# Norms of keys and queries by token: square sums as the stationary operand, and the work of five engines put in a new order

## The chip, the cores and the metric

One Trainium2 chip, all eight cores. Each core runs the same program on its own data; no core sends anything to another. The time is the device time in microseconds (us) of the slowest core. The profile is one execution on that chip, read on its slowest core, core 3. Engines: PE (TensorE; PEld is its weight load), DVE (VectorE), ACT (ScalarE), POOL (GpSimd), SP (SyncE, which issues all DMAs here).

## The reference

```
x = x + 0.5 * ffn_stack(layernorm(x), W...)      # 6 layers
x = x + single_head_attention(layernorm(x))
x = x + 0.5 * ffn_stack(layernorm(x), W...)      # the same 6 layers again

# one layer of the stack (16 heads of 64, window 32, x is [512, 128]):
q, k, v = split(shift_tokens(x) @ Wqkv)
q = q / max(|q|, 1e-12) * q_scale ;  k = k / max(|k|, 1e-12) * k_scale   # norms per token and head
q = rotary(q) ;  k = rotary_inverse_scale(k)
out = softmax(mask(q @ k_window.T * 8)) @ v_window          # 32 queries x 64 keys
x = out @ Wo + x
x = (a * gelu(gate)) @ W2 + b2 + x,  a, gate = split(layernorm(shift_tokens(x)) @ W1 + b1)
```

The change touches only how `1/|q|` and `1/|k|` are computed and applied. The arithmetic is float32.

## The kernel before

**Tiling.** Activations lie with features on the 128 partitions and tokens along the free dimension. A core runs the stack of six layers twice: the front stack on 512 tokens, the rear stack on the tokens that its half of the sequence needs. `plan()` makes 24 steps, two for each layer: in front each has 256 tokens; in the rear the first has 224 (256 in the first layer) and the second 128. So 18 steps have two token tiles of 128 (`TL` = 2) and 6 have one. A step has four **units**, one for each group of four heads (`GH` = 4): 96 units, 72 of two tiles and 24 of one. Names with a unit index `w` count units over both stacks.

**One unit.** PE projects keys and queries (`keys`, `queries`, fp32r, six matmuls each, into banks `pk`, `pq`). ACT squares both (`square_keys`, `square_queries`, L856). PE sums the squares over the 32 rows of each head (`lengths`, through the helper `sum_to_rows`, L449): the stationary operand is `head_sel` (128x32), the moving operand 64 columns of squares (32 in a one-tile step), the outputs go to the four 32-row strips of `pL`. DVE clamps (`clamp_lengths`, L1160), ACT takes Ln and Exp as a first guess of the root (`guess_lengths`, L880, L883), DVE makes one Newton step of three instructions (`root_lengths`, L1014, L1017, L1019), all on 128 columns (64 in a one-tile step), and transposes the queries' part for use by token (`queries_by_token`, L1177). PE spreads the keys' part to the 32 rows of each head (`spread_keys`, helper `spread`, L439: four matmuls with the 128x128 selector `row_sel` as stationary operand). Meanwhile DVE multiplies keys and queries with the rotary tables (`key_products`, `query_products`, L1115) and POOL adds the two terms (`rotate_keys` L1344, `rotate_queries` L1351). DVE multiplies the rotated keys by the spread norms (`normalise_keys`, L1140), SP lays them into `khat` by four DMAs (`lay_keys`, L384), and PE computes scores (`scores`, mask L562, 32x64-tiled matmuls L573). DVE takes the maxima and subtracts them, POOL scales by the queries' norms (`scale_scores`, L1329), ACT takes the exponentials (`exponentials`, L874), DVE sums rows (`sum_rows`, L1071, L1074), POOL normalises (`normalise_probs`, L1336), DVE transposes (L1083), ACT and DVE place the blocks into `band` (`place_own` L834 and L1151, `place_past` L845 to L850), PE multiplies with V (`heads`, L593, L598) and with Wo (`project_heads`, L611).

**One step** ends with the feed-forward part: `residual`, `centre`, `variance`, `spread_rstd`, `affine`, `gates` and `ups` (L653), `hide`, `down` (L680), `finish`; ACT then makes the next input but one (`next_input`, L785 to L794). `split_weights` (ACT and POOL, L1315) prepares later weights, `some_values` projects V, `save_values` (ACT, L811) copies the heads' output.

**Order.** Each engine runs one list written by hand (`body`), once for each step `n`, with units relative to `u = 4n`; an engine works through its list strictly in order, and semaphores tie the lists together. The feed-forward part of step n-2 runs between the units of later steps. All five lists are such that a unit is at a different stage on each engine.

Of the kernel before, what the change touches and what calls it, by code (L numbers as in the profile page):

```python
# [22 lines left out]
ALU = mybir.AluOpType  # L23
# [4 lines left out]
P = 128  # L28
# [26 lines left out]
KEY_SET = GH * 16  # L55
GELU_TABLES = "gelu_and_others"
# [98 lines left out]
def macaron(nc, x_t, w_qk, w_v, w_o, w_1, w_2, vec, rot, rot2, mask, ident, a_w, sel, spread_sel, roles, out):  # L155
    with ExitStack() as ctx:
# [3 lines left out]
        def sem(name):  # L160
# [36 lines left out]
        norm2 = sb("norm2", [P, 2, CTL * WIN])  # L197
        log_norm2 = sb("log_norm2", [P, 2, CTL * WIN])
        newton = sb("newton", [P, 2, 2, CTL * WIN])
        inv_rows = sb("inv_rows", [P, 2, CTL * WIN])  # L200
        inv_q = sb("inv_q", [P, 2, CTL, WIN])
# [35 lines left out]
        pL = psum[:, 7, 0:2 * CTL * WIN]  # L237
        guess = psum[:, 7, 2 * CTL * WIN:4 * CTL * WIN].rearrange("p (a s) -> p a s", a=2)
# [5 lines left out]
        p_ksp = halves(7)[:, 1, :]  # L244
# [16 lines left out]
        summed, clamped, logged, guessed, rooted, q_turned = (  # L261
            sem(s) for s in ("summed", "clamped", "logged", "guessed", "rooted", "q_turned"))
        newtoned, ln_newtoned = sem("newtoned"), sem("ln_newtoned")
        spread_k, k_norm, keys_set = sem("spread_k"), sem("k_norm"), sem("keys_set")
# [72 lines left out]
        def _(sp):  # L337
# [68 lines left out]
            def body(n, u, unit, step):  # L406

                unit(lay_keys, u - 5)
                step(next_rotary, n - 2)
                unit(load_parts, u - 6)  # L410
                unit(keep_past_keys, u - 2)
                unit(keep_past_keys, u - 1)
                unit(load_parts, u - 3)
                unit(lay_keys, u - 4)
                unit(keep_past_keys, u)
                unit(keep_past_keys, u - 3)
                unit(lay_keys, u - 3)
                unit(lay_keys, u - 2)
                unit(load_parts, u - 5)
# [9 lines left out]
        def _(pe):  # L429
# [107 lines left out]
            def lengths(w):  # L537

                pe.wait_ge(squared, 2 * w + 2)

                need(pe, clamped, w)
                need(pe, k_norm, w)
                tl = TL[w // GROUPS]
# [5 lines left out]
            def spread_keys(w):  # L549

                pe.wait_ge(rooted, w + 1)
                need(pe, k_norm, w)
                spread(inv_rows[:, 1, :], p_ksp, lambda q: with_window(w // GROUPS, q)).then_inc(spread_k, 1)
# [130 lines left out]
            def body(n, u, unit, step):  # L684

                unit(heads, u - 4)
                step(spread_rstd, n - 2)
                unit(lengths, u - 1)
                unit(scores, u - 2)
                step(gates, n - 2)  # L690
                step(ups, n - 2)
                step(down, n - 2)
                unit(spread_keys, u - 1)
                unit(project_heads, u - 4)
# [4 lines left out]
                unit(lengths, u)  # L699
                unit(scores, u - 1)  # L700
                unit(some_values, u, 1)
                unit(spread_keys, u)
                unit(keys, u + 1)
                unit(queries, u + 1)
                unit(heads, u - 2)
                unit(lengths, u + 1)
                unit(project_heads, u - 3)
                unit(keys, u + 2)
                unit(scores, u)
                unit(spread_keys, u + 1)  # L710
                unit(queries, u + 2)
                unit(some_values, u + 1, 0)
                unit(project_heads, u - 2)
                unit(heads, u - 1)
                unit(lengths, u + 2)
                unit(some_values, u + 1, 1)
                unit(project_heads, u - 1)
                unit(scores, u + 1)
                step(centre, n - 1)
                unit(spread_keys, u + 2)  # L720
                unit(keys, u + 3)
                step(variance, n - 1)
                unit(queries, u + 3)
# [17 lines left out]
        def _(act):  # L741
# [116 lines left out]
            def square_keys(w):  # L858

                act.wait_ge(k_proj, w + 1)  # L860
                need(act, summed, w)
                square(w, pk, 1)

            def square_queries(w):

                act.wait_ge(q_proj, w + 1)
                need(act, summed, w)
                square(w, pq, 0)

            def exponentials(w):  # L870
# [3 lines left out]
                run(probs[:, 0:used, :], probs[:, 0:used, :], ACT.Exp, scale=QK_SCALE * ROOT_UP).then_inc(expd, 1)  # L874

            def guess_lengths(w):

                act.wait_ge(clamped, w + 1)
                used = TL[w // GROUPS] * WIN
                run(log_norm2[:, :, 0:used], norm2[:, :, 0:used], ACT.Ln, scale=ROOT_UP ** 2).then_inc(logged, 1)  # L880
                act.wait_ge(logged, w + 1)
                need(act, rooted, w)
                run(guess[:, :, 0:used], log_norm2[:, :, 0:used], ACT.Exp, scale=-0.5).then_inc(guessed, 1)  # L883
# [42 lines left out]
            def body(n, u, unit, step):  # L926

                unit(save_values, u - 4)
                unit(guess_lengths, u - 1)
                step(affine, n - 2)  # L930
                step(gates, n - 2)
                unit(place_own, u - 3)
                step(next_input, n)
                unit(place_past, u - 3)
                unit(exponentials, u - 2)
# [534 lines left out]
```

## Time and profile before

| | |
|---|---|
| median of 3 runs | 1051.88 us (1048.24 to 1053.08) |
| the profiled execution's own time | 1049.13 us |
| its span on core 3, the slowest | 1047.3 us |
| spans of the eight cores | 1038.1 to 1047.3 us |
| mean granted clock of TensorE on core 3 | 0.939 of full speed |
| busy share of the span: PE, DVE, ACT, POOL | 85%, 72%, 70%, 46% |
| instructions of PE, DVE, ACT, POOL | 13808, 1861, 1744, 463 |

A busy share is an average over the whole span, which also holds the start, the single-head attention in the middle and the end. The views used below are the page itself, busy time of each engine by stretch, sums of waits, timelines of one engine, and groups of instructions by line and shape. The stretches are whole steps, from one step's first `gates` matmul (L653) to the next one's. A float32 matmul appears as two instructions, a pair of weight load and matmul each, an fp32r one as one.

### The profile page before, as it was taken

To read this page: it belongs to the slowest core of one execution; us is meant where nothing else is said; L and a number is where in the kernel's file an instruction comes from. 1 tells how busy PE (TensorE), PEld (TensorE's weight loads), DVE (VectorE), ACT (ScalarE), POOL (GpSimd) and SP (SyncE) were. 2 spreads that over 40 slices of the span, in tenths; PEclk is the share of its full clock that TensorE was granted. 3 is DMA by queue.
4 is the path that set the end of the run, shared out by engine and by line. 5 is a ranking of instruction groups with operands and counts; after the bars stand their busy time and mean duration, and the time that the engine had idled before them with its cause. 6 is when DMAs were issued, how large, how long until landed. Compare 5 with 4: busy or idle time off the path is not lost.

```text
span 1047.3 us, 35793 instructions; the slowest of 8 cores (1038.1 to 1047.3 us)
## 1 busy us (share of the span) xinstructions
PE 891.7 (85%) x13808; PEld 721.9 (69%) x13808; DVE 759.2 (72%) x1861; ACT 734.9 (70%) x1744; POOL 483.3 (46%) x463
## 2 busy tenths in 40 slices
PE   2789989999999999999767689898888998999985
PEld 1677767777777777777644467777777776777774
DVE  2688878888888888888524486786886876867861
ACT  2468768878788787777633257787778876777763
POOL 4355536446546556545400154555544544554420
PEclk9889999999999999999868689999999999989995
DMA  8131132123113113213400013231131131131100
GB/s 248 24 100 43 49 94 56 46 69 82 39 44 99 53 42 97 60 32 100 144 0 1 8 36 85 56 97 43 41 101 51 39 91 52 40 103 42 40 14 10
DMA packets 71639, 64.68 MB, mean 62 GB/s; under 512 B 33584, under 2 KB 59952, under 8 KB 71216
## 3 DMA queue, kind: packets, MB, share of 16 engines
q1 hardware_dynamic: 71472, 62.40, 21.4%
q8 instruction: 112, 1.84, 0.8%
q14 instruction: 55, 0.45, 0.2%
HBM read 37.67 MB, written 0.18 MB: 36 GB/s over the span
## 4 chain that ended last, share of the span: by engine, by line
PE 32%; ACT 20%; DVE 16%; issue 15%; DMA 8%; SPq 5%; POOL 3%; DVEq 0%; ACTq 0%; POOLq 0%
DMA khat<-k_normed 7%; ACT band L850 5%; PE psum L653 5%; PE psum L439 5%; SPq L384 4%; ACT band L834 4%; PE psum L573 3%; PE psum L449 3%; DVE q_terms L1115 3%; PE psum L598 3%; PE psum L680 3%; DVE row_sum L1071 2%; ACT squares L856 2%; PE psum L499 1%; ACT probs L874 1%
## 5 line engine op out<-in xcount | busy, mean ns | idle before, releaser
L1329 POOL TENSOR_TENSOR probs<-probs,inv_q 128x512 f32<-128x512 f32 (+1 forms) x96 | 91.0, 948 | 209.7 <-DVE probs L1105 209.7
L1336 POOL TENSOR_TENSOR probs<-probs,inv_sum 128x512 f32<-128x512 f32 (+1 forms) x96 | 89.8, 936 | 182.9 <-DVE inv_sum L1074 182.9
L1351 POOL TENSOR_TENSOR q_rotated<-q_terms 128x512 f32<-128x512 f32 (+2 forms) x96 | 106.8, 1113 | 110.0 <-DVE q_terms L1115 109.3
L834 ACT ACTIVATE band<-probs_t 32x256 f32<-32x256 f32 (+1 forms) x288 | 109.3, 380 | 45.3 <-DVE probs_t L1083 41.2
L499 PE MATMUL psum<-xs,wqk_split 128*128 128x256 f32 (+2 forms) x384 | 123.8, 322 | 18.1 <-POOL wv_split L1315 11.9
L1115 DVE SCALAR_TENSOR_TENSOR k_terms<-psum,vecs,rotary 128x512 f32<-128x512 f32 (+2 forms) x192 | 118.6, 659 | 19.4 <-ACT squares L856 19.3
L573 PE MATMUL psum<-khat,q_rotated 64*32 64x128 f32 x5216 | 102.5, 281 | 35.3 <-DMA khat<-k_normed 31.6
L439 PEld LDWEIGHTS psum<-inv_rows,row_sel 128*128 128x128 f32 x768 | 97.4, 195 | 33.5 <-DVE inv_rows L1019 29.8
L502 PE MATMUL psum<-xs,wqk_split 128*128 128x256 f32 (+2 forms) x384 | 113.3, 295 | 6.3 <-DVE xs L1035 6.3
L1115 DVE SCALAR_TENSOR_TENSOR q_terms<-psum,vecs,rotary 128x512 f32<-128x512 f32 (+2 forms) x192 | 118.0, 656 | 0.7 <-ACT squares L856 0.4
L856 ACT ACTIVATE squares<-psum 128x512 f32<-128x512 f32 (+2 forms) x192 | 96.4, 523 | 31.1 <-PE psum L502 29.9
L439 PE MATMUL psum<-inv_rows,row_sel 128*128 128x64 f32 (+1 forms) x768 | 103.2, 278 | 16.3 <-DVE inv_rows L1019 16.3
L573 PEld LDWEIGHTS psum<-khat,q_rotated 64*32 64x32 f32 x5216 | 76.2, 108 | 55.1 <-issue 39.6
L1344 POOL TENSOR_TENSOR k_rotated<-k_terms 128x512 f32<-128x512 f32 (+2 forms) x96 | 106.4, 1108 | 16.5 <-DVE k_terms L1115 15.7
L850 ACT ACTIVATE band<-probs_t 32x256 f32<-32x256 f32 (+1 forms) x288 | 109.5, 380 | 3.4
L598 PE MATMUL psum<-band,V 128*64 128x128 f32 (+2 forms) x1344 | 109.2, 297 | 2.8 <-ACT band L850 0.4
L500 PE MATMUL psum<-xs,wqk_split 128*128 128x256 f32 (+2 forms) x384 | 111.2, 290 | 0.0
L611 PE MATMUL psum<-heads_out,wo 128*128 128x256 f32 (+2 forms) x384 | 97.9, 382 | 3.3 <-ACT heads_out L811 3.3
L880 ACT ACTIVATE log_norm<-norm 128x128 f32<-128x128 f32 (+1 forms) x96 | 28.4, 296 | 97.0 <-DVE norm L1160 95.5
L499 PEld LDWEIGHTS psum<-xs,wqk_split 128*128 128x128 f32 x384 | 77.5, 202 | 26.6 <-issue 24.3
L598 PEld LDWEIGHTS psum<-band,V 128*64 128x64 f32 x1344 | 80.8, 141 | 15.5 <-ACT band L850 7.9
L1071 DVE TENSOR_REDUCE row_sum<-probs 128x8 f32<-128x512 f32 (+1 forms) x96 | 59.2, 616 | 35.5 <-ACT probs L874 34.9
(134 smaller groups left out, 1978.5 us busy)
## 6 DMA issues: line engine op xcount, KB each, us to landing
khat<-k_normed SPq DMA_DIRECT2D x208, 64.0 KB, 2.0
wqk<-w_qk_dram SPq DMA_DIRECT2D x48, 256.0 KB, 3.5
wv<-w_v_dram SPq DMA_DIRECT2D x12, 512.0 KB, 5.2
wo<-w_o_dram SPq DMA_DIRECT2D x12, 512.0 KB, 5.0
khat<-k_normed SPq DMA_DIRECT2D x80, 56.0 KB, 2.0
rotary<-rot_dram SPq DMA_DIRECT2D x2, 2048.0 KB, 10.8
w<-w_dram SPq DMA_DIRECT2D x12, 341.0 KB, 3.7
khat<-khat SPq DMA_DIRECT2D x48, 64.0 KB, 2.6
```

Source lines behind the costliest of these rows:

```text
L439: last = mm(by_window[:, 0:tiles_of(q), q, :], row_sel[:, q, :], rows[:, 0:tiles_of(q) * WIN], start=True, stop=True)
L499: mm(out, high, xs[:, 0, 0:TOK[n]], start=True, stop=False)
L500: mm(out, low, xs[:, 0, 0:TOK[n]], start=False, stop=False)
L502: last = mm(out, high, xs[:, 1, 0:TOK[n]], start=False, stop=True)
L573: last = mm(bank.rearrange("p (i j s) -> p i j s", i=2, s=2 * WIN)[:, :, j, :], q_rotated[rows, w % 2, ab, WIN * i:WIN * (i + 1)], khat[ro ...
L598: last = mm(p_heads[rows_out[hh], pair, P * j:P * j + wide], V[:, m % 3, j, feats[hh]], band[:, j, 2 * pair + hh, 0:wide], start=(j == 0 a ...
L834: last = run(band[rows, 0:nj, :, WIN * q:WIN * (q + 1)].rearrange("p j h t -> p h j t"), by_head(w)[rows, :, 0:nj, 1, :], ACT.Copy)
L850: last = run(band[WIN * (q - 1):WIN * q, 0:nj, :, WIN * q:WIN * (q + 1)].rearrange("p j h t -> p h j t"), by_head(w)[rows, :, 0:nj, 0, :], ...
L856: run(squares[:, qk, :, 0:TOK[w // GROUPS]], bank[:, :, 0:TOK[w // GROUPS]], ACT.Square).then_inc(squared, 1)
L1115: last = v.scalar_tensor_tensor(out=dst[:, half::2, 0:TOK[n]], in0=src[:, half, 0:TOK[n]].unsqueeze(1).to_broadcast([P, 2, TOK[n]]), scala ...
L1344: tt(k_rotated[:, :, 0:t], k_terms[:, 0::2, 0:t], k_terms[:, 1::2, 0:t], ALU.add).then_inc(k_rot, 1)
L1351: tt(q_rotated[:, w % 2, :, 0:t], q_terms[:, 0::2, 0:t], q_terms[:, 1::2, 0:t], ALU.add).then_inc(q_rot, 1)
```

## The change

`lengths`: POOL first adds the squares of the two halves of the head dimension (`add_key_squares`, `add_query_squares`, new, one instruction each on 128 x tokens). The sum, `square_sums`, is then the **stationary** operand, 128 tokens wide, and four columns of `head_sel` are the moving one: one matmul for each tile and for keys and queries. The result lies by token: 128 partitions x 16 columns (two kinds, two tiles, four heads), 8 in a one-tile step. Clamp, Ln, Exp and Newton work on that. The queries' part is ready for `scale_scores` as it is, so `queries_by_token` goes. `spread_keys` takes for each tile and head one matmul whose stationary operand is that head's column broadcast to 32 columns, whose moving operand is `identity`, and whose output is the 32-row strip of the head. `exponentials` takes another power of `ROOT_UP`, since `row_sel` no longer multiplies it in. The guess is written over `pL`.

```diff
-                pe.wait_ge(squared, 2 * w + 2)
-                need(pe, clamped, w)
+                n = w // GROUPS
                 need(pe, k_norm, w)
-                for qk in range(2):
-                    last = sum_to_rows(pL[:, qk * CTL * WIN:(qk * CTL + tl) * WIN], head_sel[:],
-                                       [squares[:, qk, half, :] for half in range(2)], tl)
+                for a in range(2):
+                    pe.wait_ge(sq_added, 2 * w + 1 + a)
+                    for j in range(TL[n]):
+                        m = rows_in(n, j)
+                        last = mm(pL[0:m, 1 - a, j, :], square_sums[:, 1 - a, P * j:P * j + m], head_sel[:, 0:GH],
+                                  start=True, stop=True)
                 last.then_inc(summed, 1)
 
             def spread_keys(w):
                 pe.wait_ge(rooted, w + 1)
-                need(pe, k_norm, w)
-                spread(inv_rows[:, 1, :], p_ksp, lambda q: with_window(w // GROUPS, q)).then_inc(spread_k, 1)
+                for j in range(TL[n]):
+                    m = rows_in(n, j)
+                    for h in range(GH):
+                        last = mm(p_ksp[HALF * h:HALF * (h + 1), P * j:P * j + m],
+                                  inv_norm[0:m, w % 2, 1, j, h:h + 1].to_broadcast([m, HALF]), identity[0:m, 0:m],
+                                  start=True, stop=True, skip_group_check=True)
+                last.then_inc(spread_k, 1)
...
             def square_keys(w):            # ACT; square_queries the same
-                need(act, summed, w)
+                need(act, sq_added, 2 * w)
...
+            def add_squares(w, qk):        # POOL
+                t = TOK[w // GROUPS]
+                need(pool, summed, w)
+                tt(square_sums[:, qk, 0:t], squares[:, qk, 0, 0:t], squares[:, qk, 1, 0:t], ALU.add).then_inc(sq_added, 1)
...
             def scale_scores(w):
-                pool.wait_ge(q_turned, w + 1)
+                pool.wait_ge(rooted, w + 1)
```

The lists of all engines are written anew. Below, a to d are the four units of one step, A to D those of the step after it, and names in angle brackets are the feed-forward work of the first of the two. The lists are printed once round; "own" and "past" are `place_own` and `place_past`, V is `some_values`.

```
PE before: keys A, queries A, V, heads b, lengths A, scores d, V, spread A, keys B, queries B, heads c,
           lengths B, project b, keys C, scores A, spread B, queries C, V, project c, heads d, lengths C, V,
           project d, scores B, <centre>, spread C, keys D, <variance>, queries D, heads A, <spread_rstd>,
           lengths D, scores C, <gates, ups, down>, spread D, project A
PE after:  keys A, queries A, V, heads b, lengths A, keys B, scores d, spread A, queries B, V, heads c,
           lengths B, keys C, project b, scores A, spread B, queries C, project c, heads d, V, project d,
           lengths C, <centre>, scores B, spread C, <variance>, V, keys D, queries D, <spread_rstd>, heads A,
           lengths D, <gates, ups>, scores C, <down>, project A, spread D
POOL after: add keys A, add queries A, rotate keys A, split, add keys B, rotate queries A, scale d,
           add queries B, rotate keys B, normalise d, split, add keys C, scale A, add queries C,
           rotate queries B, normalise A, rotate keys C, rotate queries C, scale B, add keys D, add queries D,
           split, normalise B, split, rotate queries D, rotate keys D, scale C, normalise C
ACT after the gelus: guess D, save A, own B, next_input, exponentials C, past B, square keys,
           square queries, V ...   (before: own B, next_input, past B, exponentials C, square keys, ...)
DVE after, from hide on: <hide>, clamp D, maxima C, subtract C, <finish>, root D, low_input, normalise keys D,
           sum rows C ...   (before: clamp D, root D, maxima C, <hide>, subtract C, <finish>, normalise keys D, low_input,
           ..., sum rows C)
SP: the same DMAs; three of a step's four keep_past_keys stand ahead of lay_keys D
```

## Rows read from the trace of the kernel before

**Rows 1.** The page: busy time of each engine, and the granted clock in 40 slices.

```profile
PE 891.7 (85%) x13808; PEld 721.9 (69%) x13808; DVE 759.2 (72%) x1861; ACT 734.9 (70%) x1744; POOL 483.3 (46%) x463
...
PEclk9889999999999999999868689999999999989995
```

**Rows 2.** Windows: stretch, its length, busy (x) of PE, PEld, DVE, ACT, POOL; clock.

```profile
343.10:382.93 39.83, 37.37 (x627) 30.26 (x627) 33.93 (x76) 32.18 (x74) 22.33 (x20) 1.00 0.17 44
...
868.55:912.00 43.45, 37.86 (x580) 31.51 (x580) 33.60 (x86) 32.53 (x83) 19.28 (x20) 0.97 0.13 35
912.00:940.94 28.94, 26.60 (x462) 22.37 (x462) 20.13 (x64) 21.18 (x59) 14.23 (x18) 0.91 0.34 103
```

**Rows 3.** Chain of waits' totals, 343.1 to 504.46 us: us, times, longest.

```profile
POOL probs L1336 <- DVE inv_sum L1074: 31.4, 12, 4.1
...
PEld psum L439 <- DVE inv_rows L1019: 6.0, 8, 0.9
...
PEld psum L449 <- ACT squares L856: 2.8, 6, 0.6
```

**Rows 4.** Timeline of PE, a step of two tiles: start, us, line.

```profile
353.64 0.69 PE L449 MATMUL psum<-squares,head_sel 128*32 128x64 f32 x32
354.26 0.39 PE L562 MATMUL psum<-mask,identity 128*128 128x256 bf16 x2
354.58 1.16 PE L573 MATMUL psum<-khat,q_rotated 64*32 64x128 f32 x64
355.67 0.50 PE L533 MATMUL psum<-wv_split,xs 128*128 128x512 f32 x1
...
357.11 1.10 PE L439 MATMUL psum<-inv_rows,row_sel 128*128 128x64 f32 x8 [0.47 <-DVE inv_rows L1019]
358.02 0.36 PE L499 MATMUL psum<-xs,wqk_split 128*128 128x256 f32 x1
...
360.00 0.69 PE L598 MATMUL psum<-band,V 128*64 128x160 f32 x8
360.52 0.26 PE L593 MATMUL psum<-band_past,V 128*64 128x32 f32 x4
```

**Rows 5.** Timeline of PE, a step of one tile (914 us) and L631.

```profile
914.85 0.49 PE L449 MATMUL psum<-squares,head_sel 128*32 128x32 f32 x32
915.27 0.39 PE L562 MATMUL psum<-mask,identity 128*128 128x256 bf16 x2
...
932.22 0.28 PE L631 MATMUL psum<-edge,centre_w 128*128 128x1 f32 x2
932.44 1.08 PE L439 MATMUL psum<-inv_rows,row_sel 128*128 128x32 f32 x8
```

**Rows 6.** Groups by line and shape, whole span: busy us, mean ns.

```profile
L880 ACT ACTIVATE log_norm<-norm 128x128 f32<-128x128 f32 x72 | 22.4, 310 | 74.4 <-DVE norm L1160 72.9
...
L1019 DVE SCALAR_TENSOR_TENSOR inv_rows<-newton,psum 128x128 f32<-128x128 f32 x72 | 20.7, 287 | 2.5
...
L1344 POOL TENSOR_TENSOR k_rotated<-k_terms 128x256 f32<-128x256 f32 x24 | 17.5, 727 | 3.1 <-DVE k_terms L1115 3.0
L1177 DVE STREAM_TRANSPOSE inv_q<-inv_rows 128x64 f32<-128x64 f32 x72 | 16.9, 234 | 0.6
...
L1019 DVE SCALAR_TENSOR_TENSOR inv_rows<-newton,psum 128x64 f32<-128x64 f32 x24 | 5.3, 220 | 0.8
```

**Rows 7.** Timeline of ACT from the FFN's end to a unit's squares.

```profile
346.80 1.27 ACT L834 ACTIVATE band<-probs_t 32x256 f32<-32x256 f32 x3
...
351.04 0.63 ACT L874 ACTIVATE probs<-probs 128x512 f32<-128x512 f32 x1
351.58 1.07 ACT L856 ACTIVATE squares<-psum 128x512 f32<-128x512 f32 x2
```

**Rows 8.** Timeline of POOL: the normalisation in the same stretch.

```profile
352.71 1.04 POOL L1336 TENSOR_TENSOR probs<-probs,inv_sum 128x512 f32<-128x512 f32 x1 [3.98 <-DVE inv_sum L1074]
```

**Rows 9.** One line, L1151 on DVE: min, median and max ns.

```profile
L1151 DVE COPY band<-probs_t x96: 193/271/708, 53.3 to 1027.8; 32x256 f32<-32x256 f32 x72, 32x128 f32<-32x128 f32 x24
```

More of the change, by code:

```diff
@@ L236, in macaron @@
         pS = psum[:, 2:4, 0:2 * CTL * 2 * WIN]
[L237 to L238 removed]
+        pL = psum[:, 7, 0:NORMS].rearrange("p (a j h) -> p a j h", a=2, h=GH)
+        p_ksp = halves(7)[:, 1, :]
         pV = psum[:, 4, :]
@@ L684, in body @@
             def body(n, u, unit, step):
+                unit(lengths, u - 4)
+                unit(keys, u - 3)
+                unit(scores, u - 5)
+                unit(spread_keys, u - 4)
+                unit(queries, u - 3)
+                unit(some_values, u - 4, 1)
+                unit(heads, u - 6)
+                unit(lengths, u - 3)
+                unit(keys, u - 2)
+                unit(project_heads, u - 7)
+                unit(scores, u - 4)
+                unit(spread_keys, u - 3)
+                unit(queries, u - 2)
+                unit(project_heads, u - 6)
+                unit(heads, u - 5)
+                unit(some_values, u - 3, 0)
+                unit(project_heads, u - 5)
+                unit(lengths, u - 2)
+                step(centre, n - 2)
+                unit(scores, u - 3)
+                unit(spread_keys, u - 2)
+                step(variance, n - 2)
+                unit(some_values, u - 3, 1)
+                unit(keys, u - 1)
+                unit(queries, u - 1)
+                step(spread_rstd, n - 2)
                 unit(heads, u - 4)
-                step(spread_rstd, n - 2)
                 unit(lengths, u - 1)
-                unit(scores, u - 2)
                 step(gates, n - 2)
                 step(ups, n - 2)
+                unit(scores, u - 2)
                 step(down, n - 2)
+                unit(project_heads, u - 4)
                 unit(spread_keys, u - 1)
-                unit(project_heads, u - 4)
                 unit(keys, u)
@@ L698, in body @@
                 unit(heads, u - 3)
[L699 to L723, printed above, removed]
             layer_norm(0)
@@ new lines, in body @@
+                unit(maxima, u)
+                unit(normalise_keys, u + 1)
+                unit(subtract_max, u)
+                unit(key_products, u + 2)
+                unit(sum_rows, u)
+                step(residual, n - 1)
+                unit(query_products, u + 2)
+                unit(clamp_lengths, u + 2)
+                unit(transpose_probs, u)
+                unit(root_lengths, u + 2)
+                unit(maxima, u + 1)
+                unit(place_own, u)
+                unit(subtract_max, u + 1)
@@ L1276, in _ @@
+                step(root_variances, n - 1)
+                unit(normalise_keys, u + 2)
+                unit(sum_rows, u + 1)
+                step(scale_by_rstd, n - 1)
+                unit(query_products, u + 3)
             layer_norm(0)
```

236 lines of the change are left out of this document (112 added, 124 removed).

## The prediction

> **What bounds the kernel now.** I read the page first: PE is busy for 85% of the span, DVE for 72%, ACT for 70%, POOL for 46% [rows 1]. An average over a span with a start, a middle and an end says little, so I went to the stretches of single steps next. A front step takes 39.83 us, and in it PE is busy for 37.37, DVE for 33.93, ACT for 32.18, POOL for 22.33 [rows 2]. That is a step whose PE stands still for 2.5 us. DVE and ACT are six and eight microseconds short of full, but their instructions are short and each hands over to another engine, so they are nearly as tight as PE: a microsecond taken off PE alone need not come out at the end. In a rear step of two tiles PE stands still for 43.45 - 37.86 = 5.6 us, in one of one tile for 28.94 - 26.60 = 2.3 us. TensorE's granted clock is full in the front steps and 0.91 to 0.97 in the rear ones shown. Third, the waits over four front steps: PE's weight load waits 6.0 us for DVE's Newton step (1.5 us a step) and 2.8 us for ACT's squares ahead of `lengths`; POOL waits 31.4 us for the row sums alone, so it has room [rows 3]. The reader is to see that the path runs round all engines, with PE the fullest member.
>
> **PE, `lengths`.** Before, 32 instructions in four column strips take from 353.64 to 354.26, 0.62 us, in a two-tile unit [rows 4], and 0.42 us (914.85 to 915.27) in a one-tile unit [rows 5]. After, there are 4 matmuls (8 instructions), each with 128 columns of weights and 4 moving columns. No row has that; the nearest is L631 with one moving column and the same weights: two instructions in 932.44 - 932.22 = 0.22 us, 0.11 each [rows 5], the same 0.11 that L439 with 64 moving columns takes (8 from 357.11 to 358.02) [rows 4]. So the load of the weights sets the pace, and the new `lengths` costs 8 x 0.11 = 0.89 us: **+0.27**. Bounds: 0.02 each as in L449 (0.16 us) if small ones could run ahead; 1.5 us if each load stood alone. I take 0.89. One tile: 4 x 0.11 = 0.44, no change.
>
> A rule speaks against this edit. The Trainium skill, TensorEngine Tiling (Array Packing), section "Performance Considerations", advises for a small moving side to swap it with the stationary one and to tile by columns. The kernel before does just that and the change undoes it; the two prices, 0.62 and 0.89 us, agree with the rule. By the rule alone the change would cost 72 x 0.27 = 19 us.
>
> **PE, `spread_keys`.** Before: 8 instructions, 0.91 us, also with one tile (1.08 us to the last one's end there, 1.10 in a two-tile step) [rows 4, 5]. After: 16 instructions of 128 moving columns (8 with one tile) in four column strips. Rows near it: L598 in two strips takes 0.52 / 8 = 0.065 us for 160 columns (360.00 to 360.52), which for four strips and 128 columns is 0.065 x 0.8 / 2 = 0.026; L573 has weights 32 wide and the same 128 columns in eight tiles, 64 in 1.09 us, 0.017 each, so 0.034 for half as many tiles [rows 4]. I take 0.027, nearer L598 which like the new one uses all rows: 0.43 us, **-0.48**; one tile 0.22, **-0.69**. Lower bound 0.017 x 16 = 0.27. Upper bound: the two halves of a matmul, next to each other on one strip, follow each other without any overlap, 16 x 0.11 = 1.76, +0.85. L573's adjacent halves also share a tile and overlap with others, so I hold to the first.
>
> PE's sum: -0.21 a two-tile unit, -0.67 (0.02 more for `lengths`, 0.69 less) a one-tile unit; 0.84 and 2.7 us a step.
>
> **DVE.** The step from 128 to 64 columns takes a Newton instruction from 287 to 220 ns [rows 6], 1.05 ns a column, so 16 columns would take about 170 and 8 about 160. Four instructions (clamp and three of Newton) save 4 x 0.117 = 0.47, and the transpose L1177 saves 0.23: 0.70 us a two-tile unit, 2.8 us of a step's 33.93. One tile: 4 x 0.06 + 0.2 = 0.44 a unit.
>
> **ACT.** Ln on 128 columns takes 310 ns [rows 6]; by DVE's slope two instructions lose 0.12 us or a little less each, about 0.2 a unit, 0.8 a step.
>
> **POOL.** Two additions a unit. The row nearest is the rotation of a one-tile unit, 128x256 in 727 ns, also two inputs and an add [rows 6]; so 2 x 0.73 = 1.46 us a two-tile unit, half of it for a one-tile unit as a lower bound. A step's POOL goes from 22.3 to 28.2 us of 39.8. It is hidden in sum. But each addition now stands between the squares and `lengths`, and POOL works in order.
>
> **The new orders.** The lists keep the depth; they change neighbours. Where a unit's first `lengths` comes: before, ACT's exponentials end at 351.67 and the squares at 352.65 [rows 7], POOL normalises from 352.71 to 353.75 [rows 8], PE starts `lengths` at 353.64 [rows 4]. The new list puts that normalisation ahead of both additions. Left as it is, the additions would end at 353.75 + 1.46 = 355.2 and PE would stand 1.6 us, with keys B, scores d and `spread_keys` A behind it, and ACT's guess behind those. But the exponentials also move ahead of `place_past`, which holds at least three placements like those at 346.80 (1.27 us) [rows 7]. Then POOL is free by about 352.5, the additions end near 354.0, and the stall is some 0.3 us. At other units more PE work lies ahead of `lengths`, or as little (C has V and a projection more, B has V alone, D the heads alone). For D the squares come last in ACT's list, after both placements: there I expect up to a microsecond. Against it: `keys` B now runs between `lengths` A and `spread_keys` A and scores C between `ups` and `down`, so the 1.5 us of waiting for Newton should mostly go. At the end of the feed-forward part ACT now does guess and copy of a unit ahead of the next input, some 0.8 us later; DVE does `maxima` and `subtract` ahead of `finish`. That takes back about 0.5. SP's queue holds the same DMAs; the copies of past keys move ahead of laying D, whose scores are most of a step's front away.
>
> **Sum.** For a two-tile step: PE -0.84; waits for Newton -1.0 of 1.5, with DVE's relief the reason; additions and squares late +0.6; later input +0.5: **-0.8** (between -2.3, where PE's 0.84 and the whole 1.5 come out, and +1). For a one-tile step half of PE's 2.7 comes out, **-1.3**, since its DVE, ACT and placements shrink little. 18 x 0.8 + 6 x 1.3 = 22 us. The profiled execution took 1049.1 us by itself (span 1047.3), 2.8 below the median of 1051.9. So 1027 beside it, and against the median **1030**; I give 1029.
>
> **Rivals.** (A) The forecast, 1012 to 1045: 0.50. (B) Both reliefs arrive in full: 18 x 2.3 + 6 x 2.7 = 58 us, 990 to 1012. For it: DVE's 2.8 us a step are more than PE's. Against it: ACT loses only 0.8 of 32. 0.13. (C) Nothing shows at the end, because ACT's placements hold the heads and the loop is as long as before: within 0.5% (5 us, about what a measurement of this kernel can tell from no change), 0.14. (D) The other side: POOL's additions are late. If a 1.3 us rotation or split stands ahead of the last addition in two units of four, PE loses 2 x 1.27 = 2.5 us a step there; less the 0.8 gained, +1.7 a step, 18 x 1.7 = 31: 1057 to 1085. It decides from 0.8 us of lateness a step on. For it: `square_keys` now waits on the additions too and D's squares come late. Against it: POOL's waits of rows 3. 0.15. (E) The halves of the tiled spread don't overlap: (0.85 + 0.27) x 72 = 81 us if all of it lies on the path, 1070 to 1130: 0.05. (F) POOL and DVE block each other. L1151 takes 271 ns in the median and up to 708 [rows 9], so 0.44 us is what one hit costs; one for each unit makes 42 us, less the 22: about 1072. Against it: the median says that most are not hit today. 0.03. The Trainium skill, SBUF — State Buffer, says that an operation with two SBUF inputs on DVE and one on GpSimd exclude each other for a whole instruction; these maxima agree with that.
>
> **Numbers.** Faster by over 0.5%: A and B, 0.63. Same: C, 0.14. Slower: D, E, F, 0.23. The range of 8 in 10 takes A and C whole, B to its middle and the near part of D: 1000 to 1066. A's own range is 1012 to 1045.
>
> **What would show it.** In the changed profile: `lengths` at 0.11 us an instruction; the spread's 16 in 0.4 to 0.5 us (1.7 says E); clamp and Newton near 170 ns; the additions near 730 ns (POOL near 58% busy); PE's wait for the Newton line below 1 us a step; a front step of 39 us. PE's wait ahead of `lengths`, now released by POOL, is the measure of D: above 2 us a step I am wrong. Wrong too if ACT, in the new order, becomes what PE's heads wait for by more than a microsecond a step.

## The result, and the profile of the changed kernel

The changed kernel takes 1017.7 us in the median (1015.1 to 1024.7), the kernel before 1052.5 on the same chip: a ratio of 0.969, interval 0.966 to 0.973. It is 35 us faster, where 23 were forecast; the time lies in the range. What was forecast of PE did not come, and more came from its waits than was forecast. In some executions of every kernel the cores of one die run some per cent longer at a lower clock; all ratios here leave these executions out, and one kernel below has too few others for a ratio.

**PE did not get less to do.** First the page of the changed kernel: busy times and granted clock.

```profile
PE 892.1 (88%) x11984; PEld 712.4 (70%) x11984; DVE 713.6 (70%) x1765; ACT 725.0 (71%) x1744; POOL 599.4 (59%) x655
...
PEclk9999999999999999999669898978999969989995
```

PE is busy for 892.1 us against 891.7 [rows 1], in a span 32 us shorter. The clock is full all through the front stack, as before, and lower in the rear.

Next, two front steps of each kernel on core 3, before and after (length, busy PE, PEld, DVE, ACT, POOL, clock). A pair is the better unit, as the two steps of a layer differ.

```profile
302.68:382.86 80.18, 74.23 (x1241) 60.06 (x1237) 67.28 (x150) 64.62 (x147) 44.18 (x38) 1.00 0.24 65
```

```profile
319.53:396.12 76.59, 73.98 (x1109) 59.33 (x1109) 63.18 (x143) 63.96 (x147) 55.16 (x55) 1.00 0.25 68
```

The pair takes 76.59 us instead of 80.18. PE's busy time is the same (73.98 and 74.23), DVE's is 4.1 us less, POOL's 11 more. The front step, as the mean over ten, is 38.20 us on core 3 and 38.18 on core 5; before it was 40.73 and 40.27 (core 3 had one step of 43.98). Over all eight cores it is 38.2 and was 40.4.

What the two rebuilt stages cost, from the timeline of PE in the changed kernel (start, us, line):

```profile
334.75 0.64 PE L556 MATMUL psum<-identity,inv_norm 128*32 128x128 f32 x16
335.32 0.39 PE L499 MATMUL psum<-xs,wqk_split 128*128 128x256 f32 x1
...
338.41 1.05 PE L545 MATMUL psum<-head_sel,square_sums 128*128 128x4 f32 x8
339.33 0.36 PE L499 MATMUL psum<-xs,wqk_split 128*128 128x256 f32 x1
```

The spread takes 335.32 - 334.75 = 0.57 us (forecast 0.43), `lengths` 339.33 - 338.41 = 0.92 here. The mean over the eight units of the pair is 0.55 for the spread and 1.01 for `lengths` (forecast 0.89), and 0.87 and 0.62 before. So the sum for PE is +0.39 - 0.32 = **+0.07 us a unit**, where -0.21 was forecast.

The small operations, groups by line and shape (busy us, mean ns):

```profile
L1324 POOL TENSOR_TENSOR square_sums<-squares 128x256 f32<-128x256 f32 x104 | 76.0, 739 | 105.1 <-ACT squares L862 104.9
...
L887 ACT ACTIVATE log_norm<-norm 128x16 f32<-128x16 f32 x72 | 15.6, 216 | 64.7 <-DVE norm L1166 63.5
...
L1179 DVE SCALAR_TENSOR_TENSOR inv_norm<-newton,psum 128x16 f32<-128x16 f32 x72 | 12.3, 171 | 2.5
L1166 DVE TENSOR_SCALAR norm<-psum 128x16 f32<-128x16 f32 x72 | 11.8, 164 | 10.0 <-PE psum L545 9.8
...
L1021 DVE SCALAR_TENSOR_TENSOR newton<-norm,psum 128x16 f32<-128x16 f32 x72 | 10.4, 144 | 1.6 <-ACT psum L890 1.0
```

They are as forecast: 164, 144, 171 and 171 ns (L1024 takes 171 too) for about 170, 739 ns for 730, 216 for Ln on ACT for "about 0.1 less".

**What went is PE's waiting.** Waits over four front steps of the changed kernel:

```profile
POOL probs L1350 <- DVE inv_sum L1080: 13.9, 8, 2.8
...
POOL square_sums L1324 <- ACT squares L862: 9.4, 6, 2.3
...
PEld psum L556 <- DVE inv_norm L1179: 4.0, 10, 0.6
...
PE psum L556 <- DVE inv_norm L1179: 0.8, 4, 0.2
...
PE psum L545 <- POOL square_sums L1324: 0.3, 2, 0.2
```

PE's weight load waits 4.0 us for the Newton step instead of 6.0 [rows 3], and for the matmul itself 0.8 us are left. For POOL's additions PE waits 0.3 us in four steps: forecast was 0.6 a step. The timeline of PE prints the idle time ahead of each group; added up over a pair of steps it is 5.73 us before and 2.27 after, that is 1.7 us a step less, and the groups between them fill 74.46 and 74.32 us. Half of the 3.5 us that went lay at the two rebuilt stages (1.2 ahead of `spread_keys`, 0.55 ahead of `lengths`); most of the rest lay ahead of `variance` (1.14, waiting for ACT), `down` (0.69) and the heads (0.46).

**The rear stack gave little on the slowest cores.** From the eleventh front step's `gates` to the last one, core 3 takes 534.9 us before and 534.3 after, core 5 536.9 and 531.9, core 2 533.4 and 521.8. A rear step, as the mean of ten, is 2.0 us shorter on core 0 and 0.3 on core 5, 0.9 (35.71 to 34.78) over all cores. The clock granted over the rear steps differs. Cores 0, 5 and 7 before, then cores 0 and 5 after:

```profile
657.00:1011.00 354.00, 316.26 (x5196) 264.96 (x5197) 270.18 (x758) 271.04 (x699) 171.19 (x186) 0.97 0.22 58
...
657.00:1011.00 354.00, 311.76 (x5177) 261.09 (x5178) 268.41 (x751) 267.51 (x691) 170.55 (x185) 0.97 0.21 58
...
657.00:1011.00 354.00, 314.86 (x5214) 263.55 (x5215) 271.50 (x763) 273.25 (x706) 171.15 (x186) 0.98 0.21 58
```

```profile
624.00:980.00 356.00, 312.59 (x4435) 256.03 (x4435) 261.19 (x737) 277.04 (x728) 214.59 (x269) 0.95 0.21 58
...
624.00:980.00 356.00, 323.41 (x4323) 264.87 (x4324) 258.33 (x722) 269.57 (x702) 214.62 (x270) 0.90 0.21 59
```

Before, the eight cores show 0.95 to 0.98; after, 0.90 (core 5) to 0.95 (core 0, whose span of 990.1 us is also the shortest). On core 5 the loss lies in stretches at half the clock (columns as before):

```profile
802.00:809.00 7.00, 6.34 (x101) 4.86 (x99) 5.18 (x16) 5.73 (x15) 1.44 (x2) 0.92 0.45 107
809.00:816.00 7.00, 5.17 (x93) 4.00 (x92) 3.12 (x10) 5.36 (x15) 4.49 (x7) 0.81 0.32 99
816.00:823.00 7.00, 7.00 (x44) 6.26 (x37) 5.54 (x16) 3.47 (x9) 4.34 (x5) 0.50 0.14 30
823.00:830.00 7.00, 7.00 (x70) 5.08 (x68) 2.23 (x6) 3.00 (x8) 2.33 (x5) 0.50 0.11 22
```

PE was busy for 5.17 of 7 us, with gaps, and then ran at 0.50 for 14 us, that is at 1.2 GHz.

What the change gives in the rear without this loss is read from steps at full clock. The same two rear steps, on core 0 before and core 1 after:

```profile
903.85:971.83 67.98, 61.48 (x1046) 51.51 (x1041) 53.86 (x152) 54.52 (x142) 35.22 (x38) 1.00 0.24 67
```

```profile
868.86:934.71 65.85, 58.81 (x865) 48.21 (x865) 51.14 (x145) 54.11 (x142) 43.42 (x55) 1.00 0.25 68
```

Over the ten rear steps of all eight cores, those with a clock above 0.985 are 36 of 80 before and 27 after, and they take 35.03 and 33.12 us in the mean: 1.9 us less, close to the 2.2 of the front.

### The profile page after: what moved, and what is told of

It reads as the page before. It is cut to its first block, busy times and chain, and to the rows that moved or that the text cites. A ratio compares the mean times of both kernels' runs of the same rounds, so it can differ in the third digit from the quotient of the medians.

```text
span 1015.4 us, 32241 instructions; the slowest of 8 cores (990.1 to 1015.4 us)
## 1 busy us (share of the span) xinstructions
PE 892.1 (88%) x11984; PEld 712.4 (70%) x11984; DVE 713.6 (70%) x1765; ACT 725.0 (71%) x1744; POOL 599.4 (59%) x655
## 4 chain that ended last, share of the span: by engine, by line
PE 44%; issue 19%; ACT 14%; DVE 12%; DMA 4%; POOL 4%; SPq 2%; DVEq 0%; POOLq 0%; ACTq 0%
PE psum L604 7%; PE psum L659 7%; PE psum L545 5%; PE psum L579 5%; ACT band L840 4%; PE psum L617 4%; DMA khat<-k_normed 3%; PE psum L499 3%; PE psum L502 3%; DVE q_terms L1121 2%; PE psum L500 2%; PE psum L439 2%; ACT band L856 2%; PE psum L556 2%; SPq L384 2%
## 5 line engine op out<-in xcount | busy, mean ns | idle before, releaser
L1324 POOL TENSOR_TENSOR square_sums<-squares 128x256 f32<-128x256 f32 (+2 forms) x192 | 123.5, 653 | 136.4 <-ACT squares L862 136.3
L1343 POOL TENSOR_TENSOR probs<-probs,inv_norm 128x512 f32<-128x512 f32 (+1 forms) x96 | 91.0, 947 | 148.0 <-DVE probs L1111 148.0
L579 PE MATMUL psum<-khat,q_rotated 64*32 64x128 f32 x5216 | 104.7, 286 | 15.7 <-DMA khat<-k_normed 15.6
L604 PE MATMUL psum<-band,V 128*64 128x128 f32 (+2 forms) x1344 | 112.7, 303 | 4.4 <-ACT band L856 3.1
L545 PEld LDWEIGHTS psum<-head_sel,square_sums 128*128 128x128 f32 (+1 forms) x672 | 88.9, 194 | 21.0 <-issue 12.9
L545 PE MATMUL psum<-head_sel,square_sums 128*128 128x4 f32 (+1 forms) x672 | 94.0, 253 | 4.5 <-POOL square_sums L1324 3.7
L1103 DVE TENSOR_REDUCE row_max<-psum 128x8 f32<-128x512 f32 (+1 forms) x96 | 59.8, 623 | 51.4 <-PE psum L579 49.9
```

Source lines behind the costliest of these rows:

```text
L545: last = mm(pL[0:m, 1 - a, j, :], square_sums[:, 1 - a, P * j:P * j + m], head_sel[:, 0:GH], start=True, stop=True)
L579: last = mm(bank.rearrange("p (i j s) -> p i j s", i=2, s=2 * WIN)[:, :, j, :], q_rotated[rows, w % 2, ab, WIN * i:WIN * (i + 1)], khat[ro ...
L604: last = mm(p_heads[rows_out[hh], pair, P * j:P * j + wide], V[:, m % 3, j, feats[hh]], band[:, j, 2 * pair + hh, 0:wide], start=(j == 0 a ...
L1324: tt(square_sums[:, qk, 0:t], squares[:, qk, 0, 0:t], squares[:, qk, 1, 0:t], ALU.add).then_inc(sq_added, 1)
```

## The experiments

Front step: mean of ten on core 3 (core 4 for the padded kernel *behind Newton*). Work, idle and clock: PE over two front steps, added up from its timeline as above, and the clock granted in them. Spread and lengths: the idle time ahead of these. "One run" stands where the kernel has a single time. Work is time, so it grows where the clock falls: the kernels at 0.92 have the changed kernel's matmuls and need 80 to 84 us for them instead of 74.

| kernel | ratio to before | front step | work | idle | of it: spread, lengths | clock |
|---|---|---|---|---|---|---|
| before | 1 | 40.73 | 74.46 | 5.73 | 1.58, 0.73 | 1.00 |
| changed | 0.969 | 38.20 | 74.32 | 2.27 | 0.40, 0.18 | 1.00 |
| old lists, additions late | 1.185 | 49.82 | 83.60 | 14.71 | 0, 13.21 | 0.92 |
| old lists, additions early | 1.059 | 44.18 | 80.78 | 7.62 | 0, 5.16 | 0.92 |
| new lists, old arithmetic | 1.038 | 40.12 | 74.20 | 5.76 | 4.00, 0 | 1.00 |
| DVE pad behind Newton | none | 38.24 | 74.07 | 2.35 | 0.40, 0.18 | 1.00 |
| DVE pad ahead of Newton | 0.974 | 38.54 | 73.58 | 3.38 | 2.99, 0 | 1.00 |
| DVE and ACT pad | one run | 38.86 | 73.70 | 3.87 | 3.31, 0.17 | 1.00 |
| no additions, PE sums | 1.025 | 40.89 | 81.12 | 1.11 | 0.40, 0 | 0.98 |
| additions twice | one run | 44.38 | 80.46 | 8.30 | 0.79, 6.32 | 0.92 |
| lengths in fp32r | 0.961 | 37.98 | 71.52 | 4.41 | 0.40, 1.13 | 1.00 |
| filler in the rear | 0.958 | 38.18 | 74.16 | 2.12 | 0.40, 0.18 | 1.00 |

**1. Arithmetic or order?** The first two kernels part them.

```diff
 # all five lists as before the change; on POOL:
+                unit(add_key_squares, u)
+                unit(add_query_squares, u)
                 unit(rotate_queries, u)      # and so for the other three units
```

> The new arithmetic with the old lists: square sums, lengths by token, column-tiled spread, Newton on 16 columns, but every engine keeps the order of the kernel before; POOL's two additions of a unit stand right ahead of the first of its two rotations, and the transpose of the queries' norms is gone. Theory M (most of the 2.5 us a front step comes from the arithmetic: DVE loses 2.8 us a step and the chain from squares to spread is shorter): a front step of 38.2 to 39.2 us, time 1020 to 1032. Theory O (most comes from the new order, since PE's own work hardly shrank): a front step of 40 us or more, time 1040 to 1070, with PE waiting for POOL's additions or for the Newton line.

1245.1 us, ratio 1.185 (1.180 to 1.189). Far beyond both theories. Its waits over 200 us (us, times, longest):

```profile
PEld psum L545 <- issue: 29.4, 16, 2.4
PE psum L545 <- POOL square_sums L1324: 26.4, 16, 2.2
```

In 16 units PE stands for POOL's additions 16 times, up to 2.2 us, and the load ahead of it longer. That is half of the loss: in the table a step is 9.1 us longer than before, 4.5 of them idle time and 4.6 work at the lower clock.

```diff
 # the lists of the kernel before the change, its arithmetic too, replaced by the new lists:
                 unit(root_lengths, u)
+                unit(queries_by_token, u)
```

> The old arithmetic with the new lists; the transpose of the queries' norms stands right behind each Newton step, and the additions are left out of POOL's list. Theory M: the step stays near 40 us, time 1040 to 1055. Theory O: the front step is 38.5 to 39.5 us, time 1022 to 1035. If both this and the other come out near the kernel before, the two parts need each other.

1100.2 us, ratio 1.038 (1.026 to 1.050): slower as a whole, though the front step of 40.12 is no longer than before. Theory O is wrong here, and so is M for the first kernel; the step is near M's 40 us, but the time lies outside both theories. The new order alone buys nothing in the front (40.4 us a step over all cores, as before) and costs in the rear (38.06 us a step against 35.48, at a clock of 0.91 to 0.94). Its waits over 240 us:

```profile
PEld psum L439 <- DVE inv_rows L1019: 19.0, 23, 1.0
...
PE psum L439 <- DVE inv_rows L1019: 12.0, 23, 0.7
```

The spread now waits 12.0 us on PE for Newton, about 2 us a step. The idle time of the kernel before ahead of `lengths`, `variance` and `down` is gone in these lists, and as much has come up ahead of the spread. The lists need the short chain, and the short chain needs lists in which POOL is on time.

To see whether the first result was only a bad place for the additions, they were moved ahead of `normalise_probs` of the unit two back.

```diff
+                unit(add_key_squares, u)
+                unit(add_query_squares, u)
                 unit(normalise_probs, u - 2)
```

> As the first kernel with the old lists, but POOL's two additions of a unit stand ahead of the normalisation of the unit two back instead of behind it, so PE's lengths needs less of POOL's list. Theory O' (the old lists have no room between squares and lengths, wherever POOL's additions stand: PE does only V and one unit's heads there): still slower than the kernel before, a front step of 41 to 45 us, time 1070 to 1130. Theory N (the first try was slow only for the place of the additions): front step 38 to 40 us, time 1020 to 1050.

1111.0 us, ratio 1.059 (1.053 to 1.065), front step 44.18: the place was worth 5.6 us a step. Step and time lie where theory O' had them, but its reason is only in part shown: against the kernel before, a step of the pair in the table has 0.9 us more idle time and 3.2 us more work, at a clock of 0.92.

```profile
POOL square_sums L1324 <- ACT squares L862: 27.6, 10, 3.6
...
PE psum L545 <- POOL square_sums L1324: 15.5, 12, 2.2
```

POOL itself waits for ACT's squares and PE for POOL. Only two places were tried, so a good list of that kind is not excluded.

**2. DVE's time, behind the chain and in it.** The change took 0.5 us a unit off DVE (4.1 us in eight units). These kernels give it back: in a two-tile unit the four transposes, 0.2 us each, overlap and take about 0.55 us together.

```diff
+                for i in range(2 * tl):
+                    v.transpose(scratch[:, 64 * i:64 * i + 64], inv_pad[:, 64 * i:64 * i + 64])
 # behind the last Newton instruction, or ahead of the first
```

> The changed kernel with dummy transposes on DVE behind each Newton step, four of 128x64 in a two-tile unit (two in a one-tile unit), by the rows about 0.7 to 0.9 us a unit: this gives DVE back the time that the change took off it, nothing else. Theory M says that DVE's relief is what paid: the front step grows by 1.5 to 3 us, time 1035 to 1055. Theory P (in the changed kernel PE is the wall, 97% busy in the front, and DVE has slack): the step grows by less than 0.7 us, time 1018 to 1027.

The front step is 38.24, unchanged. One time of 1018.6 us stands for it, and no ratio. Its row for two front steps:

```profile
319.87:396.29 76.42, 73.66 (x1108) 59.24 (x1109) 67.62 (x175) 63.98 (x147) 54.95 (x55) 1.00 0.26 68
```

DVE is busy for 67.62 us instead of 63.18, and the pair takes 76.42 us. DVE's relief as such was worth nothing. Theory M falls, and P holds.

> The same dummy transposes on DVE as before, 0.21 us each, four in a two-tile unit, but now ahead of the Newton step instead of behind it: the same busy time of DVE, and 0.85 us more in the chain from squares to spread, about what the change takes off that chain (0.7 us). Theory T (the chain's latency pays, DVE's busy time doesn't): the front step grows from 38.2 to 39.5 to 41 us, time 1035 to 1060, with PE waiting for the Newton line. Theory P (PE is the wall and covers it): within 0.5 us of 38.2, time 1015 to 1025.

1022.0 us, ratio 0.974 (0.968 to 0.980); front step 38.54, +0.3, both where theory P had them. Waits over 240 us:

```profile
PEld psum L558 <- DVE inv_norm L1184: 16.4, 24, 1.1
...
PE psum L558 <- DVE inv_norm L1184: 9.5, 19, 0.7
```

The spread waits 9.5 us, nearly as in the new lists with the old arithmetic, yet the step hardly grows: other idle time and some work go. Theory T is wrong in its size. (The rear's clock is 0.95 to 0.98 here, above the changed kernel's, so the front step and not the total shows the price.) Waits on one line are no measure of what the line costs.

```diff
+                run(act_pad[:], identity[:, 0:64], ACT.Copy)
                 run(view(log_norm2), view(norm2), ACT.Ln, scale=ROOT_UP ** 2).then_inc(logged, 1)
```

> The kernel with the dummy transposes ahead of the Newton step, and a dummy copy of 64 columns on ACT (about 0.25 us) ahead of each Ln as well, so that both engines have about the old arithmetic's time in the chain from lengths to spread. With the transposes alone the front step is 38.5 us, with the old arithmetic in the new lists 40.0. Theory A (the rest of that difference is ACT's time and its place in the chain): 39.2 to 40 us. Theory S (the rest is the spread itself, which is 0.3 us shorter a unit on PE): 38.5 to 38.9.

Front step 38.86 on core 3 (the one run took 1031.2 us), inside what theory S gave; cores 4 to 7 have 39.07 to 39.27, where A begins, so this does not decide between them. Of the 1.9 us between the new lists with old and with new arithmetic on core 3, DVE's and ACT's share of the chain give back 0.7. The other 1.2 are left to PE's own spread, 0.3 us a unit shorter and last in that chain, and to what was not parted further; that is argued, not shown. One rival was not tested: the old arithmetic has one buffer for the norms, so that DVE's Newton step waits until the spread of the unit ahead is done, and the changed kernel has two.

**3. POOL, the price of the change.**

```diff
-                    pe.wait_ge(sq_added, 2 * w + 1 + a)
+                    pe.wait_ge(squared, 2 * w + 1 + a)
+                        for half in range(2):
+                            last = mm(pL[0:m, 1 - a, j, :], squares[:, 1 - a, half, P * j:P * j + m], ...
```

> The changed kernel without POOL's additions: PE accumulates the two halves of the squares itself, twice the matmuls in lengths, +0.9 us of PE a two-tile unit, 3.5 us a front step, and ACT's squares wait for lengths again as before the change. Theory P (PE is the wall in the front): the front step grows by 2.5 to 3.5 us to about 41, time 1045 to 1060. Theory L (the additions' latency on POOL is part of the path, so taking it away gives back): growth of 1 to 2 us a step, 1025 to 1040.

1081.8 us, ratio 1.025 (1.019 to 1.031), front step 40.89: +2.7 for +3.4 us of PE's work a step. POOL's additions are left out of its list here, and ACT's squares wait for `lengths` again. The step is as theory P had it, the time beyond both theories. Two pairs of front steps:

```profile
259.62:340.26 80.64, 79.43 (x1174) 65.89 (x1174) 63.09 (x143) 64.35 (x147) 44.24 (x39) 1.00 0.24 64
340.26:422.49 82.23, 81.05 (x1174) 67.21 (x1174) 63.08 (x143) 64.46 (x147) 44.26 (x39) 0.98 0.23 63
```

PE is busy for 81.05 of 82.23 us, but at a clock of 0.98, so that 3.4 us is not its added work alone. At full clock the pair takes 80.64 us and PE is busy for 79.43: 2.0 us a step more than in the changed kernel, for 2.7 us of work. In the front the changed kernel's PE is close to the wall; giving it work costs three quarters of that work. About half of what the whole lost lies behind the front: from the eleventh step on core 3 takes 563.6 us instead of 534.3.

```diff
+                tt(scratch[:, qk, 0:t], squares[:, qk, 0, 0:t], squares[:, qk, 1, 0:t], ALU.add)
                 tt(square_sums[:, qk, 0:t], squares[:, qk, 0, 0:t], squares[:, qk, 1, 0:t], ALU.add)
```

> The changed kernel with each of POOL's additions done twice, +1.46 us of POOL a two-tile unit, so that each comes 0.7 us later after the square. Theory T (latency between squares and scores is what counts): front step 40 us or more. Theory P: within 0.5 us of 38.2, POOL at 90% of a front step notwithstanding.

Front step 44.38 (the one run took 1104.8 us), +6.2 for POOL's +5.5 us a step, on the side of theory T. Waits over 240 us, and two front steps:

```profile
PE psum L546 <- POOL square_sums L1326: 17.5, 28, 0.9
...
365.72:454.48 88.76, 80.27 (x1111) 63.52 (x1110) 64.19 (x143) 64.17 (x146) 66.07 (x71) 0.92 0.21 59
```

The 6.2 are two things. In the table a step has 3.0 us more idle time, which is what PE waits for POOL, and 3.1 us more work: PE's matmuls are the same, but the clock is 0.92 instead of 1.00. Against DVE's +0.3 this is the sharpest contrast of the study: 0.55 us a unit on DVE in the chain costs 0.08 a unit, 1.4 us on POOL ahead of `lengths` costs 0.75 by waiting and as much again by the clock. The three kernels with 0.92 are those in which PE waits longest ahead of `lengths`; which gaps bring the clock down was not tested.

**4. What a cheaper `lengths` buys.** The sums and the selector become fp32r, which rounds the sums.

```diff
-        square_sums = sb("square_sums", [P, 2, CT])
+        square_sums = sb("square_sums", [P, 2, CT], F32R)
+        head_sel_r = sb("head_sel_r", [P, GH], F32R)
```

> The changed kernel with the square sums and the head selector in fp32r, so that each matmul of lengths is one instruction with one load of 128 columns instead of two; the sums are rounded to that type, which changes the norms slightly. By the rows lengths then takes 0.5 to 0.6 us instead of 1.0 a two-tile unit, 1.8 us less a front step. Theory P (PE is the wall in the front): front step 36.4 to 37.2 us, 990 to 1003 in all. Theory L (another engine or the chain takes over at once): front step above 37.6, 1008 to 1018.

1008.6 us, ratio 0.961 (0.955 to 0.967); against the changed kernel's 0.969 the intervals just overlap. `lengths` falls to 0.65 us a unit, PE's work by 2.8 us a pair, but the step only by 0.2. Theory L is right: from PE's timeline (idle before, releaser),

```profile
216.00 0.35 PE L546 MATMUL psum<-head_sel_r,square_sums 128*128 128x4 f32 x2 [0.17 <-POOL square_sums L1326]
216.60 0.38 PE L546 MATMUL psum<-head_sel_r,square_sums 128*128 128x4 f32 x2 [0.24 <-POOL square_sums L1326]
```

POOL's additions are waited for at once. By this one kernel, PE and the round through the other engines are equally long in the changed kernel, within 0.3 us a step.

**5. The rear's clock.** Eight matmuls of no use run ahead of `lengths` in the one-tile steps, all of them in the rear.

```diff
+                for _ in range(8 if TL[n] == 1 else 0):
+                    mm(psum[:, 7, 128:256], identity16[:], identity16[:], start=True, stop=True, skip_group_check=True)
```

> The changed kernel with eight small bf16 matmuls of no use (128 columns each, about 0.06 us) ahead of lengths in the one-tile steps, all in the rear stack. Theory K (the rear gained nothing because TensorE's granted clock fell there from about 0.95 to 0.91, as the new matmuls stream few columns): the rear clock rises to 0.95 or more, time 1005 to 1013. Rival (the clock falls for other gaps, or the filler costs what the clock gives): clock within 0.02, time 1016 to 1030.

1006.2 us, ratio 0.958 (0.954 to 0.963), 11 us faster than the changed kernel, though PE has more to do. The front step is the same, 38.18. The rear step is 33.55 us on core 3 instead of 34.93, and the clock on all cores 0.95 to 0.99, as theory K had it (cores 0, 5 and 7):

```profile
620.00:965.00 345.00, 313.73 (x4469) 258.39 (x4465) 257.67 (x719) 268.90 (x699) 214.61 (x268) 0.95 0.23 61
...
620.00:965.00 345.00, 313.00 (x4532) 258.60 (x4530) 260.00 (x728) 272.55 (x710) 215.29 (x270) 0.97 0.23 61
...
620.00:965.00 345.00, 311.94 (x4597) 257.33 (x4597) 264.98 (x746) 279.94 (x727) 219.24 (x276) 0.99 0.23 61
```

That it is the clock, and not some other effect of the filler, is seen in two ways. In the five executions that the ratio rests on, the mean clock of the eight cores over the whole program is 0.944 to 0.949, in the four of the changed kernel 0.932 to 0.936. And rear steps with a clock above 0.985 take 33.12 us with the filler, as without it; only there are 52 of 80 of them instead of 27.

> The same with fp32r, and the eight small matmuls of no use ahead of lengths in the one-tile steps, which alone brought 1006. If the two gains add: 980 to 993. If they overlap, as a faster PE has more gaps and a lower clock in the rear: 993 to 1003.

> The same, with the eight small matmuls in every unit of the rear stack. Where PE is the wall they cost 0.45 us a unit, 24 more units, 11 us at most; if they keep the clock up in the two-tile steps too they give back more. Theory K (clock): not slower than the kernel with the filler in one-tile steps only. Rival: 3 to 8 us slower.

1006.5 us (ratio 0.958, 0.953 to 0.963) and 1005.7 us (0.957, 0.951 to 0.963): both gains together give no more than the filler alone, so that the first missed both of its ranges, and more filler does not change the time by what can be measured, so that its rival is out and theory K stands. The kernel with the filler in one-tile steps and full float32 is the one to keep; it beats both kernels.

## Why the prediction was right, and where not

The sign and the range hold, and so does one reason: less waiting, by lists that fit a shorter chain. That 1029 came so near to 1017.7 is in part luck, as two terms of the sum missed in opposite directions and a third, the clock, was put at nothing. By its steps:

- **`lengths`, +0.27**: measured +0.39. The pace of 0.11 us an instruction was right; added, as it seems, is the first load, which nothing covers after a wait (`lengths` takes 0.87 to 1.06 us from unit to unit). The rule against the change held here: this stage got dearer, from 0.62 to 1.01 us.
- **`spread_keys`, -0.48**: measured -0.32 (0.55 us, not 0.43). Strips of a column-tiled matmul do overlap, rival E is out, but 16 instructions take 0.034 us each, the value from L573 that was set aside for L598's. With that, PE's sum changes sign: this term was mis-sized, and "PE -0.84 a step" was wrong by 1.1 us.
- **DVE, -2.8 us a step**: 2.05 measured (4.1 a pair). That this relief would shorten the waits was wrong as to its mechanism: given back behind Newton it cost nothing, ahead of Newton 0.3 us a step.
- **POOL's additions, late by 0.6 us a step**: 0.1 at most was waited for. The move of `exponentials` ahead of `place_past` and of the additions ahead of normalisations suffices. But rival D was near: the same additions in the old lists cost 4 to 9 us a step, and twice as long in the new lists 6, half or more of it by a clock that D did not have.
- **Waits, net**: forecast was +0.1 (-1.0, +0.6, +0.5); measured -1.7 us a step. This is the step that failed most. The wait for Newton gave 0.6 a step; the lateness of +0.6 and the later input of +0.5 did not come, and waits that the sum did not have (`variance`, `down`, the heads) went. The two errors, PE's work and its waits, had opposite signs.
- **Front and rear**: forecast -0.8 for each two-tile step. The front gave 2.1 to 2.5, rival B's size, and the rear 0.3 to 0.6 a step on cores 3 and 5, 0.9 over all cores, where 0.8 and 1.3 were forecast. At full clock the rear gave 1.9. The clock, which the prediction read and then left out of its sum, took the difference: the filler gives back 11 us.
- **Rival C**, ACT as the wall, did not come. That a cheaper `lengths` brought 0.2 us and not 1.4 says that the round through the other engines stands close behind PE; that it is ACT in this round was not tested.
- **Rival F**: see the last section. L1151, from which its price was read, is a copy with one input from SBUF, so the sentence there on two inputs does not bear on it.

## What to carry to other kernels

When an engine is 92% busy, look at its idle time as well as at its work: here the work stayed and 60% of the idle time went. A change of arithmetic and the order around it are one edit; each alone was slower than neither. What an engine's time is worth depends on where it stands in the round, so pad each engine in turn: 0.55 us a unit on DVE was nearly free, and 1.4 us on POOL cost half its length in waiting. Read the granted clock beside every such price: when PE's work grows and its instructions do not, it is the clock, and in three of these kernels it was half of the loss or more.

## What the runs showed of the hardware

A DVE instruction that takes both inputs from SBUF was held up by a running POOL instruction. L1006 (L999 before) squares `ln_guess`; min, median, max ns before and after:

```profile
L999 DVE SCALAR_TENSOR_TENSOR ln_newton<-ln_guess x27: 192/225/293, 9.2 to 1035.7; 128x64 f32<-128x64 f32 x18, 128x32 f32<-128x32 f32 x6, 128x128 f32<-128x128 f32 x3
```

```profile
L1006 DVE SCALAR_TENSOR_TENSOR ln_newton<-ln_guess x27: 170/779/1077, 9.4 to 1003.2; 128x64 f32<-128x64 f32 x18, 128x32 f32<-128x32 f32 x6, 128x128 f32<-128x128 f32 x3
```

The new order puts it beside `scale_scores`: median 225 ns before, 779 after. In the timelines of DVE and of POOL it ends just behind POOL's instruction (352.88 + 1.06 = 353.94):

```profile
353.24 0.78 DVE L1006 SCALAR_TENSOR_TENSOR ln_newton<-ln_guess 128x64 f32<-128x64 f32 x1 [0.44 <-ACT ln_guess L758]
```

```profile
352.88 1.06 POOL L1343 TENSOR_TENSOR probs<-probs,inv_norm 128x512 f32<-128x512 f32 x1 [0.82 <-DVE probs L1111]
```

Of the 27, 15 take over 0.35 us, and each of these ends 0.05 to 0.08 us behind a POOL instruction; before the change none of the 27 met one. The Trainium skill (SBUF — State Buffer, section "SBUF: two separate sides") describes such an exclusive hold of a shared port pair, by DVE operations with two SBUF inputs among others, against a GpSimd one; this trace agrees.

L1157, the copy of rival F (L1151 before), kept its median of 270 ns (271 before). It too is held up at times, in both kernels: 16 of 96 took over 0.35 us before and 11 after, and each of them ended 0.08 to 0.15 us behind a POOL instruction. So what F feared exists, but the change did not add to it there.

TensorE's granted clock can be worth more than its work: eight matmuls that compute nothing, in each unit of the one-tile steps, raised the rear's clock from between 0.90 and 0.95 to between 0.95 and 0.99 and took 1.1% off the whole. The other way round, with each addition on POOL made twice, PE's matmuls of two front steps took 80.46 us instead of 74.32, at a clock of 0.92 instead of 1.00.
